# Second projection of a graph attention layer: the first block of rows in two halves, the second block and the vectors requested later

## The diff under test

The first block of rows is loaded in two halves of its chunks, each a high and a low tile, with a semaphore for each half; TensorE waits for the first half ahead of chunk 0 and for the second ahead of chunk 8. GpSimd waits until 13 of the 16 chunks of weights are split (`HC - W2_SLOTS`) before it issues the two attention vectors and the second block.

```diff
 W2_SLOTS = 3
+FIRST = 2
...
         x_loaded = [sem(f"x_loaded{i}") for i in range(2)]
+        x_first = [sem(f"x_first{i}") for i in range(FIRST - 1)] + [x_loaded[0]]
...
         @block.gpsimd
         def _(pool):
             for b, (at, w) in enumerate(blocks):
+                if b == 0:
+                    for i in range(FIRST):
+                        part = slice(i * HC // FIRST, (i + 1) * HC // FIRST)
+                        for tile, dram in ((x_hi, scratch_hi), (x_lo, scratch_lo)):
+                            pool.dma_start(tile[:, 0, part, 0:w], dram[part, :, at:at + w].rearrange("c p n -> p c n")
+                                           ).then_inc(x_first[i], 16)
+                    continue
                 if b == 1:
+
+                    pool.wait_ge(w_lo_ready, HC - W2_SLOTS)
                     for i, vector in enumerate((att_src, att_dst)):
                         pool.dma_start(att[:, i, :], vector[0:1, :].to_broadcast([P, D])).then_inc(att_loaded, 16)
...
         @block.tensor
         def _(pe):
 
-            pe.wait_ge(x_loaded[0], 32)
             for k in range(HC):
+                if k % (HC // FIRST) == 0:
+                    pe.wait_ge(x_first[k // (HC // FIRST)], 32)
                 pe.wait_ge(w_lo_ready, k + 1)
```

## What the kernel has to compute

```python
def _gat_layer(x, src, dst, W, a_src, a_dst, bias, concat):
    N = x.shape[0]                      # 1250 nodes
    H, C = a_src.shape                  # here 1 head, 768 columns
    h = (x @ W).reshape(N, H, C)        # x: 1250 x 2048, W: 2048 x 768
    al_s = jnp.einsum('nhc,hc->nh', h, a_src)
    al_d = jnp.einsum('nhc,hc->nh', h, a_dst)
    ...

h = jax.nn.elu(_gat_layer(x, src, dst, W1, att_src1, att_dst1, b1, concat=True))
out = _gat_layer(h, src, dst, W2, att_src2, att_dst2, b2, concat=False)
```

## Baseline

| | before |
|---|---|
| time, median of 3 | 2050.55 us (2047.8 to 2053.05) |
| the profiled execution's own time | 2051.94 us |
| its span in the trace | 2050.2 us |
| TensorE matmul busy | 1720.0 us (84%) |
| VectorE busy | 1317.2 us (64%) |
| ScalarE busy | 1080.7 us (53%) |
| GpSimd busy | 656.9 us (32%) |
| bytes moved by DMA | 146.66 MB |
| first matmul of this stage, from the span's start | 675.41 us |

### One profiled run, no edit

How to read it: one execution, slowest core, us unless ns; L and a number is a source line. 1 busy time by engine, 2 the same in 40 slices (tenths; PEclk the granted TensorE clock), 3 DMA queues, 4 the chain that set the end, 5 groups by cost and what they waited for, 6 DMA issues and landing times. The chain is left out here.

```text
span 2050.2 us, 32020 instructions
## 1 busy us (share of the span) xinstructions
PE 1720.0 (84%) x11666; PEld 966.2 (47%) x11667; DVE 1317.2 (64%) x2430; ACT 1080.7 (53%) x1887; POOL 656.9 (32%) x744
## 2 busy tenths in 40 slices
PE   4889795999997899688638999999999979439995
PEld 2444343555554466455315545454545435325663
DVE  8778778777774321596347667777776757636424
ACT  4775436877773200364313666666675873236431
POOL 7887103533341000051200433333333441330004
PEclk9999996999999899899879999999999999769998
DMA  4011100011112611031250000000000002488537
GB/s 163 1 42 42 26 14 24 18 34 35 34 34 67 216 47 37 19 103 39 106 192 16 24 9 17 9 17 9 9 1 1 1 26 77 161 300 309 192 117 272
DMA packets 88538, 146.66 MB, mean 72 GB/s; under 512 B 14866, under 2 KB 57106, under 8 KB 88384
## 3 DMA queue, kind: packets, MB, share of 16 engines
q1 hardware_dynamic: 82400, 118.21, 17.2%
q0 software_dynamic: 5984, 26.39, 3.8%
HBM read 91.13 MB, written 53.44 MB: 71 GB/s over the span
## 5 line engine op out<-in xcount | busy, mean ns | idle before, releaser
L2021 POOL TENSOR_TENSOR a_p_lo<-a_work,a_p_hi 128x416 f16<-128x416 f32 (+3 forms) x220 | 217.8, 1015 | 432.3 <-ACT a_p_hi L2087 432.3
L2133 DVE TENSOR_REDUCE a_maxima<-bank 128x1 f32<-128x418 f32 (+3 forms) x360 | 194.3, 580 | 15.4 <-PE bank L2226 10.5
L2078 ACT ACTIVATE a_work<-bank 128x416 f32<-128x416 f32 (+2 forms) x360 | 165.8, 513 | 40.0 <-PE bank L2248 39.0
L1203 POOL TENSOR_TENSOR x<-g_work,g_p_hi 128x416 f16<-128x416 f32 (+1 forms) x120 | 122.3, 1041 | 166.5 <-ACT g_p_hi L1197 165.7
L2087 ACT ACTIVATE a_p_hi<-a_work 128x832 f16<-128x832 f32 (+2 forms) x180 | 161.6, 898 | 5.2
L75 PE MATMUL bank<-g_p_hi,h_hi 128*128 128x416 f16 (+1 forms) x480 | 163.4, 340 | 0.0
L77 PE MATMUL bank<-g_p_hi,h_lo 128*128 128x416 f16 (+1 forms) x480 | 162.9, 339 | 0.0
L76 PE MATMUL bank<-x,h_hi 128*128 128x416 f16 (+1 forms) x480 | 162.8, 339 | 0.0
L258 POOL TENSOR_SCALAR h_hi<-e_iota,e_table 125x128 f16<-125x128 f16 x240 | 154.6, 666 | 12.9 <-PE bank L468 12.9
L2226 PE MATMUL bank<-a_k,a_q 128*128 128x418 f16 (+3 forms) x360 | 110.4, 351 | 54.8 <-DVE a_k L2121 33.8
L2247 PE MATMUL bank<-a_q,a_k 128*128 128x416 f16 (+2 forms) x360 | 123.9, 344 | 7.7 <-DVE a_q L2137 7.7
(11 more groups left out here) (375 smaller groups left out, 4760.8 us busy)
## 6 DMA issues: line engine op xcount, KB each, us to landing
x_w<-in_L_ffn_W SPq DMA_DIRECT2D x48, 384.0 KB, 5.3
slot_rows<-a_stack SPq DMA_DIRECT2D x2, 5184.0 KB, 22.8
x_row<-slot_rows SPq DMA_DIRECT2D x27, 384.0 KB, 3.8
slot_out<-x_y SPq DMA_DIRECT2D x27, 384.0 KB, 4.7
qkv_w<-in_L_ffn_Wqkv SPq DMA_DIRECT2D x18, 384.0 KB, 3.5
p_w<-in_L_gnn_W SPq DMA_DIRECT2D x4, 1536.0 KB, 6.8
w<-in_L_gnn_W SPq DMA_DIRECT2D x16, 384.0 KB, 5.7
p_x_hi<-hidden_hi POOLq DMA_DIRECT2D x4, 1024.0 KB, 8.4
```

The source lines that it names most:

```text
L1203: ins = pool.tensor_tensor(self.lo[:, u % 2, k + i, 0:w], work[:, i, :], self.hi[:, u % 2, k + i, 0:w], ALU.subtract)
L2021: ins = pool.tensor_tensor(p_lo[0:r, n % RING, hd, 0:w], work[0:r, n % RING, hd, 0:w], p_hi[0:r, n % RING, hd, 0:w], ALU.subtract)
L2078: ins = act.activation(work[0:r, n % RING, hd, 0:w], s.ps[2 * (n % 2) + hd][0:r, 0:w], ACT.Exp, scale=scale)
L2133: ins = dve.tensor_reduce(maxima[0:rows(t), hd * NT + t, g:g + 1], bank[0:rows(t), 0:w], AX.X, ALU.max)
```

## Measured

The edit hardly moved the run time (-0.27%).

| | before | after |
|---|---|---|
| time, median | 2050.55 us (7 runs, 2047.8 to 2053.05) | 2045.41 us (7 runs, 2042.78 to 2047.29) |
| ratio of the times, 95% interval | | 0.9973 (0.9962 to 0.9984) |
| span in the trace | 2050.2 us | 2042.5 us |
| first matmul of the stage | 675.41 us | 669.60 us |
| TensorE idle ahead of it | 21.98 us | 15.98 us |

The kernel became 0.27% faster, 5.5 us by the ratio, with 3.3 to 7.8 us inside the interval.

A forecast was written before the change was run, and what follows sets the result against it. The prediction took TensorE to bound the stage once started. A start 6 us earlier less a 3 us wait for the second block gave 3 us off 2050.5 us: 2047.5 us, range 2043.5 to 2051.5.

The forecast's parts named there:

- The start: Stage's first matmul: half the rows, 1 MB, lands near 669.3 us at 170 GB/s, so TensorE starts about 6 us earlier.
- The weights: Stage's weight chunks: three are split by TensorE's start, the others come faster without the second block, so they don't starve it.
- The second block: Second block of rows: needed at 702.5 us, lands at about 705.5, so TensorE waits 3 us.
- the price of a pair of loads: Second block's two loads: 1.2 + 11.4 us from request to landing; 15 to 17 us with vectors and last weights.
- The rival that the prediction gave: Second block lands near 717 us, the clock falls to 1.2 GHz in that wait: 2061 us; chance of slower 0.04.
- The sum: Whole kernel: 6 us from the earlier start less 3 us of wait, 3 us gained of 2050.5.

## Looking back

### Why the prediction was right about the gain's source and too low on its size

The main cause of the outcome: TensorE starts the stage's matmuls 6.0 us sooner, since it waits for 1 MB of rows instead of 2 MB. Its idle time ahead of the first matmul fell from 21.98 to 15.98 us, and the stage, from its first load's issue to its last matmul, from 172.4 to 166.2 us. With the first block in halves and nothing else changed, the kernel took 2045.25 us, and with the later request alone 2050.48 us, both against 2051.9 us for the kernel before in the same runs (ratios 0.9965, from 0.9953 to 0.9977, and 0.9999, from 0.9985 to 1.0014).

- **The start.** The prediction took the rows' share of the DMA rate, some 170 GB/s, and put the first half's landing near 669.3 us, about 6 us sooner than before. The first matmul came at 669.60. This held, and with only a quarter of the block ahead of the first matmul that matmul moved another 2.3 us forward. The 2 us to the first byte are seen in the trace before: of the load issued at 709.47 us, with nothing else on the DMA engines, their first traffic comes 1.9 us later. That the landing was met within 0.3 us is in part luck. By the same terms, 2 us and 170 GB/s, a quarter of the block should have let TensorE start 5.1 us after the first issue, and it took 5.9; and three kernels with the same half in front took 8.2, 8.4 and 9.0 us.
- **The weights.** The prediction said that they wouldn't starve TensorE. They didn't: it had no wait for them after the change. It gave the second block's absence as part of the reason, and that wasn't needed: with the block asked for at once the weights came later (the last chunk done at 700.0 us instead of 695.8), and TensorE still never waited for them. But the margin was then about 0.2 us at the twelfth of the 16 chunks (an estimate from the split's end at 693.4 us and TensorE's 1.95 us a chunk back from 703.38), where the change has 5 us at its tightest. The later request bought that safety and no time.
- **The second block: the step that failed.** The prediction had it land at about 705.5 us for a need at 702.5, and took a 3 us wait off the gain. The need is the start of TensorE's fifth bank, the first that reads this block. It landed at 702.0 for a need at 703.0, and there was no wait. Three terms were off. The request came at 688.0 us, not 689 to 691, as the thirteenth chunk was split sooner. The need came 0.5 us later. And the price of a pair of loads, 12.6 us from request to landing, was too high: it rested on a median of four loads of the low tile, 11.4 us, and these four had taken 12.7, 22.8, 10.0 and 9.3 us (rows below). The first two ran beside the weight loads, the second of them behind the vectors too. The two pairs with no weight loads beside them took 1.1 + 10.0 = 11.1 and 1.1 + 9.3 = 10.4 us. With the vectors ahead and the last weights beside, the pair took 13.9 us, not 15 to 17; the difference to the undisturbed pairs, 2.8 to 3.5 us, is about what the prediction gave to the vectors alone (3 us).
- **The wait was close, not impossible.** The second block landed only 1 us ahead of its need. With the request put off until all 16 chunks were split, 5.6 us later, TensorE stopped for 2.70 us in front of the fifth bank, and the kernel took 2050.18 us. The rival that the prediction gave, a second block that lands near 717 us and 2061 us in all, was far off.
- **The sum.** 6 - 3 = 3 us was forecast; 6 - 0 = 6 us is what the stage shows. The medians say 5.1 us and the ratio 5.5 us, with 3.3 to 7.8 inside its interval. The predicted 2047.5 us is thus 2.1 us above the measured 2045.41. The two traces differ by 7.7 us. 6.0 of them are the stage. I put the 1.7 us that are left down to scatter: the time from the stage's last matmul to the span's end was 1216.6 us before and 1214.9 after, and between 1213.9 and 1216.6 in the four experiments, none of which changed anything there.

The four 1 MB loads of the low tile in the kernel before, in order, from issue to landing:

```profile
p_x_lo<-hidden_lo POOLq DMA_DIRECT2D x1, 1024.0 KB, 12.7
...
p_x_lo<-hidden_lo POOLq DMA_DIRECT2D x1, 1024.0 KB, 22.8
...
p_x_lo<-hidden_lo POOLq DMA_DIRECT2D x1, 1024.0 KB, 10.0
...
p_x_lo<-hidden_lo POOLq DMA_DIRECT2D x1, 1024.0 KB, 9.3
```

Why did the second block in the queue cost the first almost nothing, while it slowed the weights (a weight load took 6.3 us in the median with the halves alone, 3.5 us with the whole change)? Both blocks are loaded by GpSimd on one queue, the weights by SyncE on another. Before, the first block's last tile landed 12.7 us after its issue and the next block's 22.8 us after its own; with that next block asked for 24 us later, the first matmul came only 0.4 us sooner. By the Trainium skill, "DMA: Bandwidth & Descriptors", section "Queues, rings and completion order", each DMA engine takes the packets of different queue rows in turn. The trace agrees. From 669 to 672 us, while loads of both queues were under way, the engines took 144 packets of the rows' queue and 146 of the weights' before the change, and 154 and 152 after it. So the weights share the engines with the rows' queue for as long as anything stands in it, and the second block makes that time longer. The same section says of the queues of SyncE and ScalarE that an engine consumes the descriptors of one ring in order, though a later one may finish its write first. For GpSimd's queue this case shows that the rows' loads landed in the order of their issue; that the order in the queue is why the second block didn't delay the first is argued from this, not shown by itself.

### What to carry to other kernels

Where an engine waits for a load as a whole but consumes it in pieces, split the request at the smallest piece that keeps it fed until the next one lands; here halving 2 MB in front of the first matmul was worth 6 us. Putting off later requests pays only if they delay something that the critical engine waits for: requests further back on the same queue didn't (0.4 us at most), though they did slow the loads of another queue until about 0.2 us of lead was left, and each us of delay uses up slack at their own consumer (1 us was left). Before pricing a load by a median, look whether its few instances ran under the same traffic.

### What the runs showed of the hardware that wasn't expected

TensorE's short stops in this stage cost no clock. Before the change it ran at full clock until it went idle for 21.98 us; the granted clock was 1.00 from 650 to 655 us and 0.64 from 655 to 660, and behind the wait it ran 4.8 us at 1.2 GHz (matmuls 0.32 us apart) before it was given 2.4 GHz. The other five traces show the same behind waits of 14.14 to 21.73 us, with 3.0 to 5.5 us at 1.2 GHz. After the stops of 2.70 and 2.30 us it went straight on at full clock. The windows across each stop and behind it, first with the request after all 16 chunks, then with a quarter first:

```profile
703.50:706.40 2.90, 0.28 (x2) 0.00 (x0) 2.61 (x9) 0.81 (x2) 2.29 (x2) 1.00 0.75 188
706.50:710.00 3.50, 3.50 (x22) 2.14 (x23) 2.72 (x10) 0.00 (x0) 0.00 (x0) 1.00 0.97 294
```

```profile
699.50:702.00 2.50, 0.20 (x3) 0.01 (x1) 2.32 (x8) 0.72 (x2) 2.01 (x2) 1.00 0.33 82
702.00:705.00 3.00, 3.00 (x19) 1.83 (x20) 2.75 (x10) 0.00 (x0) 0.28 (x1) 1.00 0.92 276
```

The third figure from the end, the granted clock, is 1.00 in all four. So not every idle stretch cost clock here: those of 2.30 and 2.70 us didn't, those of 14.14 us and more did. The slower outcome that the prediction weighed had the clock fall in a stop of some 14 us in front of the fifth bank; no run here had such a stop there.
